# Zeros of the causal mask by GpSimd, another order of the attention batch, and two reordered prologues

**Trace summary.** One profiled execution on the slowest core, in us unless ns is written; L12 is line 12 of the kernel. 1 busy time (PEld: TensorE's weight loads), 2 busy tenths in 40 slices (PEclk: granted clock), 3 DMA queues, 4 the chain that ended last, 5 costly groups with the idle time before them and its releaser, 6 DMA issues.

```text
span 1146.0 us, 19809 instructions
## 1 busy us (share of the span) xinstructions
PE 1011.9 (88%) x7048; PEld 878.6 (77%) x7064; DVE 756.9 (66%) x1494; ACT 485.8 (42%) x776; POOL 309.8 (27%) x465
## 2 busy tenths in 40 slices
PE   1679888988884999997659999999999999999995
PEld 1467666766663877776538999999999999999994
DVE  6546776777555699998853523666666666665666
ACT  1536565655551200000443212565655655653322
POOL 1432122321230577775430460000000000004332
PEclk9869998899886999998859999999999999999998
DMA  8341235333501244444200453577777777664433
GB/s 295 90 96 40 59 93 130 83 84 96 129 2 45 69 133 134 134 134 143 76 0 1 171 201 105 173 242 248 237 237 235 233 241 226 225 210 130 137 112 110
DMA packets 82363, 158.60 MB, mean 138 GB/s; under 512 B 7576, under 2 KB 35352, under 8 KB 82304
## 3 DMA queue, kind: packets, MB, share of 16 engines
q1 hardware_dynamic: 74880, 134.73, 37.8%
q0 software_dynamic: 7424, 23.08, 6.6%
HBM read 99.89 MB, written 36.78 MB: 119 GB/s over the span
## 4 chain that ended last, share of the span: by engine, by line
PE 47%; DVE 4%; issue 1%; ACT 1%; POOLq 0%; ACTq 0%
PE psum L1862 28%; PE psum L1881 13%; PE psum L1793 2%; PE psum L1817 1%; PE psum L1785 1%; DVE stats L1556 1%; DVE xs L1553 1%; PE psum L1826 0%; PE psum L1774 0%; DVE got L1685 0%; DVE xs L1690 0%; DVE n L1569 0%; DVE ve L1562 0%; DVE xl L1647 0%; ACT xs L1462 0%
## 5 line engine op out<-in xcount | busy, mean ns | idle before, releaser
L1079 PE MATMUL psum<-kv,toep 128*128 128x288 f32 x640 | 155.4, 406 | 0.8 <-ACT cT L977 0.8
L1079 PEld LDWEIGHTS psum<-kv,toep 128*128 128x128 f32 x640 | 121.5, 190 | 34.5 <-ACT cT L977 1.0
L1408 POOL DMA_INDIRECT got<-yg,slot_i x32 | 32.3, 1008 | 404.1 <-DMA yg<-yout 361.1
L1862 PE MATMUL psum<-xh,wh_g 128*128 128x256 f32 (+1 forms) x468 | 134.2, 287 | 0.0
L1862 PE MATMUL psum<-xl,wh_u 128*128 128x256 f32 (+1 forms) x468 | 131.8, 282 | 0.0
L1862 PE MATMUL psum<-xl,wh_g 128*128 128x256 f32 (+1 forms) x468 | 131.4, 281 | 0.0
L1862 PE MATMUL psum<-xh,wl_u 128*128 128x256 f32 (+1 forms) x468 | 131.4, 281 | 0.0
L1862 PE MATMUL psum<-xh,wh_u 128*128 128x256 f32 (+1 forms) x468 | 131.3, 281 | 0.0
L1862 PE MATMUL psum<-xh,wl_g 128*128 128x256 f32 (+1 forms) x468 | 131.0, 280 | 0.0
L1472 ACT ACTIVATE hh<-hr 128x256 fp32r<-128x256 f32 (+1 forms) x117 | 48.9, 418 | 149.5 <-DVE hr L1656 149.5
L1656 DVE TENSOR_TENSOR hr<-sil,psum 128x256 f32<-128x256 f32 (+1 forms) x117 | 48.7, 416 | 72.4 <-ACT sil L1468 72.4
(11 more groups left out here) (251 smaller groups left out, 2471.6 us busy)
## 6 DMA issues: line engine op xcount, KB each, us to landing
stg_g<-in_wg SPq DMA_DIRECT2D x23, 704.0 KB, 4.4
stg_u<-in_wu SPq DMA_DIRECT2D x23, 704.0 KB, 4.3
xg<-zero SPq DMA_DIRECT2D x32, 368.0 KB, 3.9
stg_d<-in_wd SPq DMA_DIRECT2D x23, 512.0 KB, 3.9
xrow<-xg SPq DMA_DIRECT2D x23, 512.0 KB, 5.2
yg<-yout SPq DMA_DIRECT2D x23, 512.0 KB, 4.9
toep<-krow SPq DMA_DIRECT2D x32, 256.0 KB, 3.4
qst<-hi SPq DMA_DIRECT2D x48, 128.0 KB, 2.4
```

Of the source, the lines that this page charges most:

```text
L1079: ins = mm(psum[:, 4 * e + lb, :].rearrange("p (b n) -> p b n", n=YROW)[:, :, 0:PAIRN], toep[e][:, d], kv[e][:, mb * B:(mb + 1) * B, :], s ...
L1408: nc.gpsimd.indirect_dma_start(out=got[i % 2][:, t, w, :], out_offset=None, in_=yg_rows, in_offset=bass.IndirectOffsetOnAxis(slot_i[:, w, ...
L1862: ins = mm(psum[0:w, f, i * J:(i + 1) * J], ww[j.wp][i][:, k, f0:f0 + w], xx[j.xe][:, k, :], start=(k == 0 and ww is wh and xx is xh), sto ...
```

**Old kernel.**

| what | value |
|---|---|
| median of 3 runs (lowest to highest) | 1152.47 us (1149.67 to 1153.33) |
| the profiled execution's own time | 1147.78 us |
| its span | 1146.0 us |
| TensorE busy | 1011.9 us (88%) |
| VectorE, ScalarE, GpSimd busy | 756.9 (66%), 485.8 (42%), 309.8 us (27%) |

**Task.**

```python
x = layernorm(x + attn(x, w_qkv, w_proj))         # 16 heads of 32
x = layernorm(x + xattn(ctx, ctx, x, ssm, D, 8))  # long convolution of k*v, times q
x = layernorm(x + ffn(x, router_w, ...))          # 8 experts, top 2, and a shared one
# attn: rows quantised to 8 bit, weights ternary (scaled by the mean of |w|)
qkv  = bitlinear(x, w_qkv)
attn = softmax(where(causal, q @ k.T * SCALE, NEG))
out  = bitlinear(attn @ v, w_proj)
# ffn, each expert:  silu(x @ wg) * (x @ wu) @ wd
```

**Modification.** In the attention batch the mask's products in `scores` are dropped; GpSimd writes zeros into the two diagonal blocks of the exponentials (`mask`), of which there are three buffers instead of two. The values of batch b+1 are computed at the start of batch b and not at the end of batch b-1; the maxima's heads go one or two at a time, from step 5 to the batch's end, instead of by pairs from step 4. The stacking DMAs are issued by quarter, with a semaphore for each half of the heads, and GpSimd's part of them one batch later. Before the first batch, the mean and the ternary form of the qkv weights no longer wait for the projection's weights, and the two tiles of keys change places. In the expert layer's prologue, rows go through variance and norm by chunks of 256 instead of 512, a third pair of row buffers is added, and the gate-and-up passes of the first two jobs are done between the chunks.

```diff
-        mask_st = sb("mask_st", [P, P], BF16)
-        pt = sb("pt", [P, 2, 2, N + P])
+        pt = sb("pt", [P, PT, 2, N + P])        # PT = 3
-        kst = [sb(f"kst{i}", [P, H, N], F32R) for i in range(2)]
+        kst = [sb(f"kst{i}", [P, H, N], F32R) for i in (1, 0)][::-1]
...
# SyncE, stack(b, e)
-                if isinstance(b, int) and b < 2:
+                if b == 1:
                     sp.wait_ge(s_wT, WALL // 2)
+                sp.wait_ge(hi_ready, OG // 2 * b + OG // 2)
+                for j in range(HG):
+                    rows = slice(DH * j, DH * (j + 1))
+                    for dst, g0, at in SHIFTS:
+                        if j != at:
+                            sp.dma_start(stack_rows(dst, e, at, j), hif[rows, g0:g0 + NG, :]).then_inc(s_stack[e][j // 2], 16)
...
# GpSimd
+            def mask(b, p):
+                n = PAIRS * b + p
+                pool.wait_ge(exp_done, n + 1)
+                for at in (0, N):
+                    diagonal = pt[:, n % PT, :, at:at + P]
+                    ins = nc.gpsimd.affine_select(out=diagonal, in_=diagonal, compare_op=ALU.is_ge, fill=0.0, base=0,
+                                                  pattern=[[0, 2], [1, P]], channel_multiplier=-1)
+                ins.then_inc(mask_done, 1)
...
             def batch(b, e):
-                    rstd_guess(b - 1)
-                    low_parts(b + 2)
-                    pool.wait_ge(st_ps, PAIRS * (b + 1))
-                    stack_low(b + 2, e)
+                mask(b, 0)
+                if b + 1 < B:
+                    pool.wait_ge(lo_ready, OG // 2 * (b + 2))
+                    stack_low(b + 1, 1 - e, 0)
+                mask(b, 1)
+                if b + 1 < B:
+                    stack_low(b + 1, 1 - e, 1)
+                for p in range(2, PAIRS):
+                    mask(b, p)
+                    if p == 6 and b:
+                        rstd_guess(b - 1)
...
+                if b + 2 < B:
                     low_parts(b + 2)
...
# VectorE, ahead of the batches
+            weight_sums(0)
             quantize(0)
+            weight_sums(1)
+            link(weight_sums(2))
+            weight_mean(0, slice(0, WT))
+            values_scale(0)
             quantize_out(0)
+            for i in range(WT // WCH):
+                ternary(i)
+            quantize(1)
...
# TensorE, scores(b, e, p) and values(b, e, p)
-                    mm(psum[:, bank, 0:P], identb[:], mask_st[:], start=True, stop=False, skip_group_check=True)
-                    mm(psum[:, bank, N:N + P], identb[:], mask_st[:], start=False, stop=False, skip_group_check=True)
...
-                pe.wait_ge(exp_done, PAIRS * b + p + 1)
+                pe.wait_ge(mask_done, n + 1)
...
# TensorE, batch(b, e)
+                if ahead:
+                    values_of_inputs(b + 1, 0)
...
+                scores(b, e, 0)
+                if ahead:
+                    values_of_inputs(b + 1, 1)
+                scores(b, e, 1)
+                scores(b, e, 2)
+                values(b, e, 0)
+                scores(b, e, 3)
+                values(b, e, 1)
+                turn_values(b, 0)
+                if b:
+                    turn_rows(b - 1)
+                scores(b, e, 4)
+                turn_values(b, 1)
+                values(b, e, 2)
+                if b:
+                    project(b - 1)
+                for p in range(5, PAIRS):
+                    scores(b, e, p)
+                    heads(1)
+                    turn_values(b, p - 3)
+                    heads(1)
+                    values(b, e, p - 2)
+                    heads(2)
...
# TensorE, the expert layer's prologue
-                for u in range(12):
+                for u in range(8):
                     turn_conv(u)
+                turn_chunk(0)
+                turn_conv(8)
+                turn_conv(9)
+                for f, part in enumerate([(j0, 0), (j0, 1), (j0, 2), (j1, 0), (j1, 1), (j1, 2)]):
+                    if f < 3:
+                        pe.wait_ge(res2, 5 + f + 1)
+                    gate_and_up(*part)
+                    turn_chunk(f + 1)
+                    logits(f)
+                    if f:
+                        turn_logits(f - 1)
+                    if 1 <= f < 4:
+                        turn_conv(2 * f + 8)
+                        turn_conv(2 * f + 9)
+                turn_chunk(7)
+                logits(6)
+                turn_logits(5)
+                down(j0)
+                logits(7)
+                turn_logits(6)
-                passes(job, after={1: prefix})
+                passes(job, after={2: prefix})
...
# VectorE, the same prologue (ScalarE's goes with it)
+                for f, hidden_rows in enumerate([(j0, 0), (j0, 1), (j0, 2), (j1, 0), (j1, 1), (j1, 2)]):
+                    hidden(*hidden_rows)
+                    low_chunk(f + 1)
+                    if f + 4 < NA:
+                        conv_rows(f + 4)
+                    if f + 3 < NA:
+                        scales2(f + 3)
+                    if f + 4 < NA:
+                        variance(f + 4)
+                low_chunk(7)
+                choose()
-                passes(job, after={0: choose, 1: place})
+                passes(job, after={2: place})
```

More of the change, by code:

```diff
@@ L94, in build @@
         qs = sb("qs", [P, TB])
-        vinv = sb("vinv", [P, TB])
+        vinv = [sb(f"vinv{i}", [P, TB]) for i in range(2)]
+        wsum = sb("wsum", [P, WALL])
+        wtot = sb("wtot", [P, 2])
+        wscale = sb("wscale", [P, 2])
         xqT = sb("xqT", [P, KC, N], BF16)
@@ L172, in build @@
         st_ps = sem("st_ps")
-        s_stack = [sem("s_stack0"), sem("s_stack1")]
-        s_low = [sem("s_low0"), sem("s_low1")]
+        s_stack = [[sem(f"s_stack{e}{half}") for half in range(2)] for e in range(2)]
+        s_low = [[sem(f"s_low{e}{half}") for half in range(2)] for e in range(2)]
         stack_copy = sem("stack_copy")
@@ L205, in bankbf, with turn_bank, stacked, stack_done @@
             return psum[:, k, :].bitcast(BF16)
-        def stacked(b, e, each):
-            return each // 2 * b + each - each // 2 * e
+        def turn_bank(i):
+            return i if i < WT // 2 else 4 + i - WT // 2
+        def stacked(b, each):
+            return each * (b // 2 + 1)
+        def stack_done(eng, b):
+            for half in range(2):
+                eng.wait_ge(s_stack[b % 2][half], stacked(b, STACK[half]))
+        def low_done(eng, b):
+            for half in range(2):
+                eng.wait_ge(s_low[b % 2][half], stacked(b, LOW[half]))
         def all_batches(batch):
@@ L271, in _ @@
             each = NT // parts
-            for b in range(2, B - 2):
+            for b in range(1, B - 3):
                 ahead(b, b % 2)
-                at = each * (b - 2)
+                at = each * (b - 1)
+                stack_done(sp, b + 2)
+                low_done(sp, b + 2)
                 sp.dma_start(cin[:, at + 1:at + 1 + each, :], ctx_tok[:, at:at + each, :]).then_inc(s_cin, 16)
+            ahead(B - 3, 1)
             ahead(B - 2, 0)
@@ L319, in low_parts, with stack_low @@
                                             ALU.subtract).then_inc(lo_ready, 1)
[L321 to L326, removed]
+            def stack_low(b, e, half):
+                for j in range(2 * half, 2 * half + 2):
+                    rows = slice(DH * j, DH * (j + 1))
+                    nc.gpsimd.dma_start(out=stack_rows(kst, e, 2, j), in_=real[rows, NG:2 * NG, :]).then_inc(s_low[e][half], 16)
+                    if half:
+                        nc.gpsimd.dma_start(out=stack_rows(qst, e, 1, j), in_=real[rows, 0:NG, :]).then_inc(s_low[e][half], 16)
+            def mask(b, p):
[6 more added lines that the diff above has]
+                ins.then_inc(mask_done, 1)
             def rstd_guess(b):
@@ L442, in batch, with exponential @@
-            def batch(b, e):
-                softmax(b, e)
-                if not (isinstance(b, int) and b == B - 1):
-                    max_columns(b + 1)
[L446 to L456, removed]
+            def exponential(b, p):
+                n = PAIRS * b + p
+                act.wait_ge(st_ps, n + 1)
+                if n >= PT:
+                    act.wait_ge(pv_done, n - PT + 1)
+                s = 2 * (p % 2)
+                nc.scalar.activation(pt[:, n % PT], psum[:, s:s + 2, 0:N + P], ACT.Exp, scale=SCALE).then_inc(exp_done, 1)
@@ new lines, in batch @@
+            def batch(b, e):
+                final, ahead = b == B - 1, 1 <= b < B - 1
+                if ahead:
+                    values_in(b + 1, 1 - e, 0)
+                exponential(b, 0)
+                if ahead:
+                    values_in(b + 1, 1 - e, 1)
+                exponential(b, 1)
+                if not final:
+                    copy_piece(b + 1, 1 - e, 0)
+                exponential(b, 2)
+                values_out(b, 0)
+                if not final:
+                    copy_piece(b + 1, 1 - e, 1)
```

(206 more changed lines are left out.)

415 lines of the change are left out of this document (184 added, 231 removed).

**Forecast.** It took TensorE as the attention batches' limit, with TensorE waiting in both prologues. Gains of 20 us (batches), 8 (first batch) and 14 (expert prologue) sum to 42: 1152.5 to 1110, rounded up to 1112 us, range 1085 to 1143.

**Effect.** Faster: a run takes 2.8% less time than it did.

The changed kernel takes 1119.27 us (median of 4 runs, 1119.01 to 1120.92) against 1152.9 us before: a ratio of 0.9715, with a 95% interval from 0.9691 to 0.9738, or 33.6 us less. The profiled execution of it took 1120.92 us; its span is 1119.2 us. The two profiled executions are 26.9 us apart and not 33.6, since that of the kernel before (1147.78 us) lies under its median; so marks read from the two traces don't add up to the difference of the medians.

The account below looks back on a forecast made before the run.

Parts of the forecast that it names:

- TensorE sets the pace in the batches; 32 mask products less are 2.5 us a batch, 20 us in eight: Attention batches: TensorE is the limit; dropping 32 mask products, priced 3.3 us a batch, counts as 2.5 us, 20 in eight.
- GpSimd's idle time holds the zeros, and a third buffer keeps the latency off TensorE: Attention batches: GpSimd's zeros, 10 us a batch, fit its idle time; a third probability buffer hides their latency from TensorE.
- the 1.3 us estimated: Attention batches: GpSimd's two selects of 256 elements a pair, estimated from its 1274 ns subtraction of 512 elements.
- The forecast's way to a slower kernel: Attention: selects cost twice the estimate, 21 us a batch; values wait, 3 to 5 us more each; about 1165 us; slower 0.11.
- 8 us from the first batch: Before the first batch: weight means, transposes and stacks of batch 0 stop waiting for the projection's weights, gaining 8 us.
- 14 us from the expert prologue: Expert prologue: two gate-and-up passes, 17 us, fill TensorE's 23.7 us idle; VectorE's chain grows by hidden rows; 14 us counted.
- The clock may drop again where TensorE has less to do: Whole kernel: possible lower TensorE clock with less work, the reason for rounding 1110 us up to 1112 us.

**Why the forecast held in size and failed in one of its causes.**

The kernel got 33.6 us faster. Two causes carry the gain: the expert prologue, 19.0 us, and the row maxima's heads, which are now spread to the batch's end, 17.5 us (measured with the mask on TensorE). With the mask put back on TensorE the kernel took 1105.9 us against 1149.6 us before, 43.7 us less. The move of the mask to GpSimd, from which the forecast drew most, costs 13.4 us of that.

By runs: the new attention layer alone, with the old expert layer, brought 11.3 us (1138.3 us against 1149.6 us); the expert prologue brings 19.0 us more, to 1119.3 us. That is 30.3 us; the other 3.3 us are that the kernel before took 1149.6 us beside these runs and 1152.9 us beside the change. Putting the mask back on TensorE in the changed kernel brought 13.4 us, so the attention's other changes (order, stacking, first batch) are worth about 11.3 + 13.4 = 24.7 us, if the mask's move costs the same beside either expert layer. The heads' 17.5 us are part of these.

Point by point:

- *"TensorE sets the pace in the batches; 32 mask products less are 2.5 us a batch, 20 us in eight."* This step failed, twice. TensorE was busy some 26 of 30 us, but taking work from it did not shorten the batch by as much. With no mask work on either engine a full batch takes 31.2 us, with all products on TensorE 31.5 us, though TensorE is busy 27.9 us in the one and 29.5 us in the other: of 1.6 us dropped, 1.25 us turn into waits. So the products are worth 0.3 us a batch. They were also priced too high: the old trace shows them starting some 57 ns apart (below), 1.8 us a batch, where the forecast took 103 ns from their weight loads and counted 2.5 us.

```profile
309.66 0.22 PE L742 MATMUL psum<-mask_st,identb 128*128 128x128 bf16 x1
309.71 0.22 PE L743 MATMUL psum<-mask_st,identb 128*128 128x128 bf16 x1
309.77 0.22 PE L742 MATMUL psum<-mask_st,identb 128*128 128x128 bf16 x1
309.83 0.22 PE L743 MATMUL psum<-mask_st,identb 128*128 128x128 bf16 x1
```

- *"GpSimd's idle time holds the zeros, and a third buffer keeps the latency off TensorE."* The first half is true on average and false at the moment that counts. A pair's zeros take 0.77 us at a batch's start and 0.9 us on average, less than the 1.3 us estimated, and GpSimd is far from full. But in the program's order the zeros stand behind 5 us of subtractions at a batch's start; TensorE waits 1.30 us for the first pair, and after the wait the granted clock goes to 0.50, mostly for nearly 7 us. The one full batch in which the wait was there and the clock stayed (the second of the eight) took 32.6 us; three with the wait and the long fall took 34.3 to 34.6, one with a fall of 3.4 us took 32.9; without wait and fall it is 31.2 to 31.5. So the wait costs about 1.2 us and the long fall 1.6 to 2.0 us more. With only the first two of eight pairs masked by TensorE the kernel took 1104.2 us, 15.1 us less: the whole loss lies in the queue at the batch's start. The forecast's way to a slower kernel named this wait, but from zeros at twice their estimated cost; they cost less, and their place in the order made the wait. The Trainium skill's page "TensorE: Matmul & The Clock Gate", section "Part 1: The HAM clock gate", says that a hardware monitor sets the clock to half or full by how busy the engine has been of late. The trace agrees for most starts, with TensorE busy 3.54 us of the 5 around the fall, and not for all, as the second batch shows.
- *Where the attention's gain came from instead.* The forecast gave the order of the batch no price. The maxima's heads now fill the batch's end: with the heads started one step sooner and none at the end, the kernel with the mask on TensorE went from 1105.9 to 1123.4 us, and a full batch from 31.5 to 33.9 us, near the 34.1 to 34.6 us of the kernel before. TensorE's 11.5 us of waits for the stacking DMAs are gone as well, in that kernel too, so it isn't the heads' place that took them away; the earlier or the halved stacking is the likely cause, which no run separates. In a full batch at full clock they are worth little beside the heads, but in the old trace the clock fell behind one of them and that batch took 40.6 us, 6 us more than its neighbours.
- *"8 us from the first batch."* The first exponential comes 3.8 us sooner (77.0 instead of 80.8 us): the direction was right, the size half. The forecast had no sum behind the 8 us, and no run takes these changes back alone. TensorE's granted clock is 0.50 between 60 and 80 us, where it was 0.60 before, with the engine busy 15.3 of 20 us.
- *"14 us from the expert prologue."* The way was right, the size too low: 19.0 us by runs, 17.5 us in the traces. The reason is only partly the one given, passes that fill TensorE's gaps. Moving the two passes out of the prologue cost 8.8 us; the rest comes with the finer chunks and their third pair of buffers, which shorten the chain of adding, variance and norm to the first job's pass from 69.6 to 58.6 us. The two passes of 8.53 us each saved 7.2 us of their 17 in the trace, since VectorE's part of them went onto the chain, as the forecast said. A new wait of 2.4 us for the scattered rows gives some of it back.
- *"The clock may drop again where TensorE has less to do."* It dropped, mostly behind a wait. With three quarters of the mask's products gone and no wait it stayed at 1.00 at the starts of the full batches. With all of them and the zeros gone it dropped once, for 3.4 us, and in both of these kernels the first batch ran at a lower clock than with all products (0.72 and 0.74 against 0.95 between 80 and 110 us); whether less work has a part in that is open.

The total, 1119.3 us, came out near the forecast (1112 us) by luck, because two errors cancelled: 20 us were counted for a move that costs 13.4, and nothing for the attention's new order and stacking, which are worth some 21 us (24.7 us less the first batch's 3.8).

**What to carry to other kernels.**

When work is moved to an engine that has idle time, look at what stands ahead of it in that engine's order at the moment when the result is wanted; an average busy share of a third says nothing about it. A product that lies ahead of a wait on a busy engine may be nearly free: price it by leaving it out, or by the starts of its neighbours, and not by its own duration. And a short wait on TensorE is dearer than it looks where the granted clock falls behind it.

**What the runs showed of the hardware that was not expected.**

Behind a wait of 1.3 us at a batch's start the granted clock fell from 1.00 to 0.50 in several batches of the changed kernel, although TensorE was busy 3.54 us of the 5 around it, and in the next five 4.98. With the mask of the first two pairs on TensorE, and so without the wait, the clock stayed at 1.00 at these starts. A stacking DMA's wait of 2.7 us in the kernel before was followed by 13.7 us at 0.50.

A VectorE operation with two inputs in SBUF can take as long as the GpSimd operation beside it. In the changed kernel's expert prologue, three of VectorE's six subtractions for the hidden rows took 3.38, 3.44 and 2.59 us, each beside a GpSimd subtraction for the weights' low parts; the other three took 0.42 or 0.43 us. One such pair, from the chain of waits and from GpSimd's timeline:

```profile
562.38 3.44 DVE hl L1783
562.30 3.23 POOL L1485 TENSOR_TENSOR wl_u<-stg_u,wh_u 128x1408 fp32r<-128x1408 f32 x1
```

With the passes moved behind the prologue all six took 0.42 us, but other small VectorE operations then stood beside the same GpSimd work and took 1.6 to 2.0 us instead of 0.15; so this isn't the price of the passes alone. VectorE's scaling of 512 elements of x, with one such input and a factor for each row, took 484 ns before, 613 ns in the changed kernel, 483 ns with the zeros left out and 491 ns with the first two pairs' zeros left out. At that time GpSimd both issues stacking DMAs and writes zeros, and no run separates the two. The Trainium skill's "GPSIMD Engine Reference", section "Key points", says that GpSimd shares its SBUF interfaces with VectorE and contends with those of its instructions that run in a 2-port mode or have two inputs in SBUF. The subtractions agree; in which mode the scaling ran, no run shows.

The same code can take 4.9 us more for its place in time: the old expert prologue took 69.6 us to its first pass in the kernel before, and 74.5 us behind the new attention layer, with the clock at 0.50 for longer.
